# Where the last row maxima and the expert weight splits stand around the attention units of a four-layer kernel

### What does this kernel compute?

```python
def _L1_attn_ref(hidden_states, Wqkv, Wo):
    ...
    qkv = hidden_states @ Wqkv
    q = qkv[..., :nH * d].reshape(B, S, nH, d)
    k = qkv[..., nH * d:nH * d + d]
    v = qkv[..., nH * d + d:]
    scores = jnp.einsum('bqhd,bkd->bhqk', q, k) * scale
    ...
    scores = jnp.where(causal[None, None], scores + alibi[None], NEG_INF)
    probs = jax.nn.softmax(scores, axis=-1)
    attn = jnp.einsum('bhqk,bkd->bqhd', probs, v).reshape(B, S, H)
    return attn @ Wo

def _L1_ffn_ref(x, W_gate, b_gate, W_e, b_e):
    ...
    logits = x @ W_gate + b_gate
    _, top_idx = jax.lax.top_k(logits, TOP_K)
    y_all = jax.nn.relu(jnp.einsum('bsd,edh->bseh', x, W_e) + b_e)
    y = jnp.take_along_axis(y_all, top_idx[..., None], axis=2)
    return y.mean(axis=2)
```

### What was edited?

- Step 9 loses 12 groups of maxima: its five places with 3, 3, 3, 3 and 4 groups become two places with 2 each, so the projections of the second batch follow the last norm of C. The 12 groups go to the units: each unit now takes up to 5 groups (4 where a unit ends a tile's group of heads), with the fifth behind the product with V, in units 0 to 27.
- In the units the maxima rotate through three PSUM banks (0, 1, 7) in place of two, which they share there with the transposes of the attention output (turned); the score tiles use banks 4 and 5 first, and the wait for the banks of the projections' maxima moves to the third score matmul of unit 0.
- The expert weights are fetched from GpSimd's queue in place of SyncE's, from the end of the projections on. Each split of experts 0 to 5 is cut into two halves of the depth; the high half moves from VectorE to ScalarE, and the pieces stand in units 12 to 36 (before: whole splits in units 28 to 36).
- On VectorE the division of the attention output stands first in its unit.

```diff
@@ -336,35 +336,46 @@
             return 2 * units[u][0] + units[u][1]
 
         max_groups = [(tt, h) for tt in range(TT) for h in range(0, HEADS, max_heads(tt))]
-        places = [((TT, i), 2) for i in range(1, 5)] + [((TT + 1, i), 4 if i == 4 else 3) for i in range(5)]
+        places = [((TT, i), 2) for i in range(1, 5)] + [((TT + 1, 0), 2), ((TT + 1, 1), 2)]
         places += [(("p", i), 6) for i in range(len(proj[1]))]
-        places += [(("u", u, i), 1) for u in range(NU) for i in range(4)]
+        UP = 5
+        places += [(("u", u, i), 1 if i < 4 else 0 if ends(u) else 1) for u in range(NU) for i in range(UP)]
         max_at, turn_at, max_tiles = {}, {}, []
         done, late = 0, []
         for place, room in places:
             max_at[place] = max_groups[done:done + room]
             done += len(max_at[place])
             max_tiles += max_at[place]
-            turn_at[place] = [tt for tt, since in late if done - since >= 3 or since == len(max_groups)]
+            turn_at[place] = [tt for tt, since in late if done - since >= 3 or since == len(max_groups) and place[2:] == (1,)]
             late = [(tt, since) for tt, since in late if tt not in turn_at[place]]
             max_tiles += [(tt, "t") for tt in turn_at[place]]
             late += [(tt, done) for tt, h in max_at[place] if h + max_heads(tt) == HEADS]
         assert done == len(max_groups) and not late
-        p_groups = [g for i in range(len(proj[1])) for g in max_at["p", i]]
-        ring_max = Ring(S, "max", banks(0, 2), [g for g in max_tiles if g not in p_groups])
-        ring_maxp = Ring(S, "maxp", banks(2, 2) + banks(6, 2), p_groups)
-
-        def max_ring(key):
-
-            return ring_maxp if key in p_groups else ring_max
-
-        ring_sc = Ring(S, "score", banks(2, 2, 2), [(u, half) for u in range(NU) for half in range(2)])
-        ring_pv = Ring(S, "pv", banks(6, 1), range(2 * TT))
-        ring_pt = Ring(S, "pt", banks(7, 1), range(2 * TT))
-
-
         LEAD = 2
         LEAD_AT = NU - 5
+        p_groups = [g for i in range(len(proj[1])) for g in max_at["p", i]]
+        unit_tiles = []
+        for u in range(LEAD_AT):
+            for i in range(UP):
+                unit_tiles += max_at["u", u, i] + [(tt, "t") for tt in turn_at["u", u, i]]
+            unit_tiles += [("turned", group(u - 2))] if ends(u - 2) else []
+        assert not any(max_at["u", u, i] or turn_at["u", u, i] for u in range(LEAD_AT, NU) for i in range(UP))
+        ring_max = Ring(S, "max", banks(0, 2), [g for g in max_tiles if g not in p_groups and g not in unit_tiles])
+        ring_maxp = Ring(S, "maxp", banks(2, 2) + banks(6, 2), p_groups)
+        ring_u = Ring(S, "unit", banks(0, 2) + banks(7, 1), unit_tiles)
+
+        def max_ring(key):
+
+            return ring_maxp if key in p_groups else ring_u if key in ring_u.index else ring_max
+
+        ring_sc = Ring(S, "score", banks(4, 1, 2) + banks(2, 1, 2), [(u, half) for u in range(NU) for half in range(2)])
+        ring_pv = Ring(S, "pv", banks(6, 1), range(2 * TT))
+        ring_pt = Ring(S, "pt", banks(7, 1), [("turned", i) for i in range(2 * TT) if ("turned", i) not in unit_tiles])
+
+        def turned(i):
+
+            return ring_u if ("turned", i) in ring_u.index else ring_pt
+
         STEPS_D = TT + 3
         ring_lead = Ring(S, "lead", banks(0, 2), [(kind, t) for kind in ("aT", "w") for t in range(LEAD)])
         tail = []
...
@@ -393,7 +404,11 @@
         NW = len(pieces) - NE
         N_EARLY = 5
         early_piece_at = {59: [0], 60: [1, 2], 62: [3], 63: [4]}
-        split_at = {28: [0], 30: [1], 32: [2], 33: [3], 35: [4], 36: [5]}
+        N_SPLIT = 6
+        high_at = {12: (0, 0), 13: (0, 1), 15: (1, 0), 16: (1, 1), 22: (2, 0), 23: (2, 1), 24: (3, 0), 25: (3, 1),
+                   31: (4, 0), 32: (4, 1), 33: (5, 0), 34: (5, 1)}
+        low_at = {14: (0, 0), 15: (0, 1), 17: (1, 0), 18: (1, 1), 27: (2, 0), 28: (2, 1), 29: (3, 0), 30: (3, 1),
+                  33: (4, 0), 34: (4, 1), 35: (5, 0), 36: (5, 1)}
 
         def stage(i):
 
...
@@ -610,20 +625,16 @@
                             sp.dma_start(dst, QK_OUT[i % 2][half][0:HD if key[0] == "k" else P]).then_inc(S(f"qk_out{i % 2}"), 16)
                         if n:
                             qk_load(mine[n - 1])
-                        if n == 1 and b:
+                        if n == 2 and b:
                             minus_max_rows(1)
                     qk_load(mine[-1])
                     if b == 0:
                         minus_max_rows(0)
-                load_piece(NW)
-                load_piece(NW + 1)
                 for tt in range(2, TT):
                     minus_max_rows(tt)
                     if tt == 4:
                         rings_p[1].wait_full(sp, ("v", 1))
                         sp.dma_start(BEB, broadcast(I["b_e"], P)).then_inc(S("b_e_in"), 16)
-            for i in range(NW + 2, NW + NE):
-                load_piece(i)
             for tt in range(TT):
                 sp.wait_ge(S("Dx_new"), tt + 1)
                 sp.dma_start(out[:, tt, :], X[:, tt, :]).then_inc(S("out"), 16)
...
@@ -656,6 +667,14 @@
                             pool.dma_start(L16[32 * g:32 * g + 32, c0:c1],
                                            lora_dram[part][half][:, at_col:at_col + c1 - c0]).then_inc(S(f"lora_in16_{part}"), 16)
                         at_col += c1 - c0
+
+            rings_p[1].wait_full(pool, ("v", 1))
+            for i in range(NW, NW + NE):
+                name, src, n, _ = pieces[i]
+                slot, loaded, _, previous = stage(i)
+                if previous is not None:
+                    pool.wait_ge(S("piece"), previous + 1)
+                pool.dma_start(slot[:, 0:n], src).then_inc(loaded, 16)
 
 
         @block.scalar
...
@@ -867,16 +897,13 @@
                     ring_sc.wait_full(act, key)
                     nc.scalar.activation(PT4[:, u % 2, 2 * half:2 * half + 2, :], ring_sc.at(key),
                                          ACT.Exp).then_inc(ring_sc.free(key), 1)
-                for i in range(4):
-                    minus_max_all(("u", u, i))
+                    for i in ((0, 1), (2, 3, 4))[half]:
+                        minus_max_all(("u", u, i))
+                if u in high_at:
+                    expert_high(*high_at[u])
                 if u == LEAD_AT:
                     for t in range(LEAD):
                         a_high(t)
-
-            def expert_high(e):
-                slot, loaded, count, _ = stage(NW + e)
-                act.wait_ge(loaded, 16 * count)
-                high(EW[e][0], slot.rearrange("p (k d) -> p k d", k=KC), WSCALE, S("expert_high_act"))
 
             deviation("C", "y", 0, EPS * WSCALE ** 2)
             a_high(LEAD)
...
@@ -884,7 +911,8 @@
             deviation("C", "y", 1, EPS * WSCALE ** 2)
             t_high("D", 0, ring_tail, ("TD", 0))
             deviation("D", "x", 1, EPS)
-            expert_high(NE - 2)
+            for k in range(2):
+                expert_high(NE - 2, k)
             for s in range(LEAD + 1, STEPS_D):
                 if s < TT:
                     a_high(s)
...
@@ -1259,20 +1276,21 @@
 
                 ring_pv.wait_full(dve, i)
                 if i >= 2:
-                    ring_pt.wait_full(dve, i - 2)
+                    turned(i - 2).wait_full(dve, ("turned", i - 2))
                 V.tensor_copy(OT[:, i % 2, :], ring_pv.at(i)).then_inc(ring_pv.free(i), 1)
 
             def divide(i):
 
                 tt, G = i // 2, i % 2
-                ring_pt.wait_full(dve, i)
-                pt = ring_pt.at(i).rearrange("p (c d) -> p c d", d=32)
+                key = ("turned", i)
+                turned(i).wait_full(dve, key)
+                pt = turned(i).at(key).rearrange("p (c d) -> p c d", d=32)
                 V.reciprocal(RDEN[:, i % 2, :].rearrange("p (c a) -> p c a", a=1), pt[:, :, HD:HD + 1]).then_inc(S("rden"), 1)
                 dve.wait_ge(S("rden"), i + 1)
                 o_ = ATTN[:, tt, 256 * G:256 * G + 256].rearrange("p (g n d) -> p n g d", g=4, n=4)
                 V.tensor_tensor(o_, pt[:, :, 0:HD].rearrange("p (n g) d -> p n g d", n=4),
                                 RDEN[:, i % 2, :].rearrange("p (n g a) -> p n g a", n=4, a=1).to_broadcast([P, 4, 4, HD]),
-                                ALU.mult).then_inc(ring_pt.free(i), 1)
+                                ALU.mult).then_inc(turned(i).free(key), 1)
 
             def a_low(tt):
                 cols_ = slice(P * tt, P * tt + P)
...
@@ -1296,16 +1314,15 @@
                 if u == LEAD_AT + 1:
                     for t in range(LEAD):
                         a_low(t)
+                if ends(u - 3):
+                    divide(group(u - 3))
                 row_maxima(("u", u, 0))
                 if ends(u - 2):
                     sums(group(u - 2))
-                row_maxima(("u", u, 1))
-                row_maxima(("u", u, 2))
-                if ends(u - 3):
```

(66 more changed lines are left out.)

### Where does the old version spend its time?

The page is one execution under the profiler, slowest core; times in us unless marked ns, Lnnn a source line. Parts: engine busy times, 40 slices in busy tenths (PEclk is TensorE's granted clock), DMA queues, the critical chain, the costliest instruction groups (busy, mean ns, idle before and its releaser), DMA issues.

```text
span 804.8 us, 10565 instructions
## 1 busy us (share of the span) xinstructions
PE 737.0 (92%) x4046; PEld 346.2 (43%) x4046; DVE 608.3 (76%) x1071; ACT 418.9 (52%) x575; POOL 10.0 (1%) x26
## 2 busy tenths in 40 slices
PE   0678999999999999999679999999899999999996
PEld 0333444444444555555445344333235444444442
DVE  7989989999976666635879677667958787666866
ACT  6989999999986211111102444544563333222322
POOL 1120000000000000000000000000000000000000
PEclk9989999999999999999869899999999999999999
DMA  9782212311543102017025702000440000000000
GB/s 315 205 213 96 71 66 78 105 54 53 151 140 119 66 1 29 1 46 117 0 28 97 172 2 107 2 1 1 158 158 1 1 14 14 13 1 14 14 14 26
DMA packets 23241, 55.59 MB, mean 69 GB/s; under 512 B 4456, under 2 KB 11944, under 8 KB 21048
## 3 DMA queue, kind: packets, MB, share of 16 engines
q1 hardware_dynamic: 22456, 51.89, 22.6%
q0 software_dynamic: 736, 3.03, 1.3%
HBM read 49.38 MB, written 5.54 MB: 68 GB/s over the span
## 4 chain that ended last, share of the span: by engine, by line
PE 81%; DVE 10%; ACT 6%; issue 2%; DMA 1%; SPq 0%; DVEq 0%; ACTq 0%
PE psum L1423 45%; PE psum L1647 9%; PE psum L1729 4%; PE psum L1606 4%; ACT arena L682 4%; PE psum L1570 3%; DVE arena L1199 3%; PE psum L1714 3%; PE psum L1689 3%; PE psum L1414 2%; PE psum L1607 1%; PE psum L1716 1%; DVE arena L1263 1%; PE psum L1737 1%; PE psum L1452 1%
## 5 line engine op out<-in xcount | busy, mean ns | idle before, releaser
L1423 PE MATMUL psum<-arena 128*128 128x512 f16 (+3 forms) x1984 | 383.2, 351 | 1.7 <-DVE arena L965 1.7
L1423 PEld LDWEIGHTS psum<-arena 128*128 128x128 f16 x1984 | 177.5, 98 | 201.8 <-DVE arena L1000 2.2
L682 ACT ACTIVATE arena<-arena 128x1024 f32<-128x1024 f32 x174 | 171.7, 1059 | 5.6 <-DVE arena L983 5.4
L1199 DVE TENSOR_REDUCE arena<-psum 128x1 f32<-128x512 f32 (+3 forms) x176 | 107.7, 638 | 42.1 <-PE psum L1607 40.5
L868 ACT ACTIVATE arena<-psum 128x1024 f32<-128x1024 f32 x80 | 80.4, 1022 | 77.7 <-PE psum L1716 39.8
L668 ACT ACTIVATE arena<-psum 128x512 f16<-128x512 f32 (+1 forms) x74 | 39.8, 564 | 124.6 <-PE psum L1414 53.1
L965 DVE SCALAR_TENSOR_TENSOR arena<-psum,arena 128x512 f16<-128x512 f32 (+1 forms) x74 | 46.0, 642 | 69.9 <-ACT arena L668 69.9
L1606 PE MATMUL psum<-arena 80*128 80x128 f16 (+3 forms) x256 | 72.3, 322 | 9.6 <-DVE arena L1199 7.7
L910 ACT ACTIVATE arena<-arena 128x512 f32<-128x512 f32 x64 | 45.5, 720 | 61.1 <-DVE arena L1346 60.9
L1647 PE MATMUL psum<-arena 128*128 128x512 f16 (+1 forms) x370 | 74.0, 351 | 0.0
L1714 PE MATMUL psum<-arena 80*128 80x512 f16 x160 | 60.3, 398 | 2.5 <-DVE arena L1199 2.1
(11 more groups left out here) (105 smaller groups left out, 655.5 us busy)
## 6 DMA issues: line engine op xcount, KB each, us to landing
arena<-in_w_e SPq DMA_DIRECT2D x8, 1024.0 KB, 5.0
arena<-in_codes_gu SPq DMA_DIRECT2D x14, 512.0 KB, 5.0
arena<-in_codes_attn SPq DMA_DIRECT2D x8, 512.0 KB, 9.9
arena<-in_x SPq DMA_DIRECT2D x4, 1024.0 KB, 7.4
arena<-q_half SPq DMA_DIRECT2D x32, 128.0 KB, 4.6
arena<-in_codes_down SPq DMA_DIRECT2D x7, 512.0 KB, 4.8
arena<-in_scales_down SPq DMA_DIRECT2D x14, 256.0 KB
q_half<-arena SPq DMA_DIRECT2D x16, 128.0 KB, 1.9
```

The source lines that it names most:

```text
L682: nc.scalar.activation(WB[n % 8], WB[n % 8], ACT.Prelu, bias=bias, scale=scale, alpha=slope).then_inc(S("line"), 1)
L1199: V.tensor_reduce(MX[:, tt, h:h + g], ring.at(key)[:, 0:g * w].rearrange("p (g w) -> p g w", g=g), AX_X, ALU.max).then_inc(ring.free(key), 1)
L1423: ins = mm(dst, l, r, start=(i == 0), stop=(i == len(pairs) - 1))
```

### How long did it take before?

| | |
|---|---|
| median of 3 runs | 803.51 us (802.58 to 805.01) |
| the profiled execution's own time, and its span | 806.59 us, 804.8 us |
| mean granted TensorE clock | 0.971 of full speed |
| TensorE matmuls busy | 737.0 us (92%) |
| VectorE busy | 608.3 us (76%) |
| ScalarE busy | 418.9 us (52%) |
| GpSimd busy | 10.0 us (1%) |
| chain that ended last, by engine | PE 81%, DVE 10%, ACT 6%, issue 2%, DMA 1% |

### What was expected?

The prediction took TensorE as the limit in the units with maxima and in everything behind the late units. Its terms, -9 + 4 + 1 - 2 + 3 - 5 = -8 us, gave 795.5 us, range 787.5 to 801.5.

### Did it help?

Faster: a run takes 2.6% less time than it did.

The changed kernel takes 783.95 us (median of 4 runs, 782.8 to 784.43) against 804.26 us: ratio 0.9735, 95% interval 0.9688 to 0.9781, or 20.3 us less. The forecast was 795.5 us, with 787.5 as its lower bound. The profiled execution took 783.9 us, its span is 782.1 us (before: 804.8), so the trace has 22.7 us to place; the mean granted clock rose from 0.971 to 0.979. That is 2.4 us more than the medians differ by: the profiled execution of the kernel before was itself 2.3 us above its median, and in which stretch that excess lies is not known.

What follows compares the result with a forecast made beforehand.

Steps and rivals of the forecast that it cites:

- the attention units: Units with maxima: TensorE is the limit, but five groups a unit bring VectorE close to the pace; +3 us.
- some waits: Units with maxima: what a third bank removes, given no size of its own within the +3 us.
- Moving 12 groups into the units: Units with maxima: twelve groups of 0.64 us and two experts' low halves load VectorE with about 12 us more.
- The start of the projections: Between the last norm of C and the second batch's projections: 12 groups leave, projections start about 9 us earlier.
- The clock over the first projections: First projections: low clock over about 10 us of dense matmuls loses some 4 us; wider groups made there add 1.
- The join of projections and units: Between projections and units: banks 4 and 5 scored first and the wait for the projections' maxima moved; -2 us.
- The late units (28 to 39): Late units: six high splits leave VectorE, three low ones come earlier, ScalarE gains about 4 us; -5 us.

### Why was the prediction wrong?

The change made the kernel 20.3 us faster (803.5 to 804.3 us before, 783.95 after); the forecast was 8 us faster, with a range that ended at 787.5. The direction was right, the size was not. The main cause of the gain is the third PSUM bank for the tiles of maxima in the 40 attention units (scores, exponentials and a product with V each; 28 or 29 of them also make groups of scores of which VectorE only takes row maxima): with it alone (and the division of the attention output moved to the front of VectorE's unit, which goes with it) the kernel took 792.89 us, 11.3 us less than before, and without it, the division still in front, the changed kernel took 796.68 us, 12.7 us more.

**The step that failed: the attention units.** The prediction took the units with maxima as bound by TensorE, reading it as busy for 116.0 of 121.9 us, and let the third bank remove "some waits" without a size; with 12 more groups and VectorE fuller it came to 3 us more. They became 5.5 us shorter from the product with V of unit 0 to that of unit 27 (111.3 to 105.8 us). The busy figure was misread. With the third bank alone the same 720 or so matmuls were busy for 100.4 us in place of 105.4, at the same full clock: a score matmul of 512 columns is 0.38 us long in the rows, but the next one starts 0.22 us behind it where there is no gap, so each gap adds up to 0.16 us of busy time, and TensorE's busy time shrank along with the gaps. The Trainium skill, "Perfetto Trace Analysis", section Identifying the Most-Contended Engine, says that matmul busy time is a poor measure of how near TensorE is to its limit, because matmuls are pipelined; these windows agree (105.4 and 100.4 us for the same work). What had the information was the wait of the weight loads for VectorE's row maxima: 15.7 us in 37 waits before, 8.1 us in 14 after, 2.4 us in 4 with the third bank alone, and 33.2 us in 60 in the changed kernel on two banks. Each was under 2 us long, VectorE was busy for only 71% of the stretch before (79.3 of 111.3 us), and neither engine was the limit: the handover of two banks was. The Trainium skill, "Perfetto Trace Analysis", section Matmuls, advises to let independent groups of matmuls rotate through different banks so that emptying one overlaps the next; here two banks were such a rotation already, and the third was worth 10 us more.

**One part of that step was right in kind.** Moving 12 groups into the units does cost time there: 4.4 us with two banks and 3.4 us with three. The pieces of the expert splits cost 1.2 us more among them. Against these stood the bank's 10.2 us, to which the sum had given no term of its own: 3.4 + 1.2 - 10.2 gives about the 5.5 us less.

**The start of the projections: right.** 12 groups were to leave the stretch between the norm and the projections and bring them 9 us forward; it was 8.9 us.

**The clock over the first projections: right in kind, too large.** TensorE still sat idle in the norm (4.24 us before, 3.51 us after), the clock still fell there, and the low stretch moved onto the projections (0.50 from 406 to 414 us). With it and with the heavier groups there, +5 was forecast; from the first projection matmul to the first score, with the wait between them taken off (2.14 us before, none after), it is 26.7 against 23.7 us, so +3. How much of that is the clock and how much the groups was not separated. The full clock came back at about 415 us, where before, under the maxima, it took until 419.5.

**The join of projections and units: right in kind, too small.** TensorE's wait there for the last row maxima of the projections was priced at 2 us, and it was 2.1 us. Unit 0's product with V moved 5.6 us closer to the end of the projections: 2.1 us of wait, and 3.5 us because behind that wait the clock stood at 0.50 for 6.7 us, and after the change it did not fall. The prediction did not ask what a wait does to the clock behind it. With the old order of banks and the old wait put back, the changed kernel took 786.5 us, 2.5 us more, with a wait of 1.66 us and about 3 us of scores at half clock.

**The late units (28 to 39): right size by luck, wrong reason.** 5 us were forecast, 5.7 us came, and the forecast gave them to the expert splits being cut and moved off VectorE. With the old splits and fetches put back the kernel took 781.39 us, 2.6 us less than with the new ones, and its late units were as short (32.55 against 32.53 us). What had made them long was one chain: VectorE entered the splits late, behind maxima that ran into unit 28, then waited 1.66 us for weights, TensorE waited 2.27 us behind it, and the clock fell to half for about 7 us (0.52 from 580 to 586 us, 0.87 in the 4 us behind). Either of two other parts broke it: with the moved groups alone the late units took 31.8 us, with the third bank alone 33.9 us, against 38.2 us. With the bank alone the same waits were there, but shorter (0.94 us for weights, 1.55 us of TensorE), and the clock did not fall. So this gain belongs to no single part, and the gains of single parts must not be added: 11.3 us for the bank alone and 7.7 us for the moved groups alone both contain it.

The gain was 12.3 us larger than forecast. In the traces the difference is made up of 8.5 us in the units, 3.6 at the join, 2 over the projections and 0.7 in the late units, all on the same side; that is 14.8 us, less the 2.4 us by which the two traces differ more than the medians.

What stays open: 1.2 us of the 2.6 us that the old splits save are seen in the units, where a piece of 1.22 us on VectorE delays a division and with it a bank; the rest arose where the clock came back earlier, and whether the splits or the execution at hand decided that was not tested. Each stretch is read from one execution of a kernel, so differences of a few tenths of a microsecond between them carry little.

### What carries over to other kernels?

Where two engines hand PSUM tiles to each other and neither is busy all the time, count the short waits of the one for the other's release by number and total, and try one more bank before taking work away. Don't take a TensorE that is busy for 95% of a stretch as its limit: compare what the same matmuls take where they run without gaps. When pricing a wait of about 2 us on TensorE, allow for a low clock behind it (at the join 3.5 us on top of 2.1 us; elsewhere nothing), and test parts of a change alone before giving each a share, since several may cure the same stall.

### What did the runs show of the hardware?

- From the join on, a wait of TensorE of 1.7 to 2.3 us was followed in five places by a granted clock of half speed: about 7 us of it behind 2.14 us (in the kernel before, and again with the third bank alone), about 7 us behind 2.27 us, and some 3 us behind 1.66 us twice. A wait of 1.55 us, in the late units with the third bank alone, was not: the clock stayed at 1.00. Nor was one of 1.72 us at 78.25 us in the kernel before (1.00 in the 6.75 us behind it), so the length of the wait alone does not decide. Nor were many shorter ones: in the 119.5 us of units 0 to 27 of the changed kernel on two banks, with 60 waits of the weight loads (33.2 us in total) and none of the matmuls' own over 1.3 us, the clock was 1.00. What sets the length of the low stretch, and why 1.66 us did it and 1.72 us did not, stays open. The Trainium skill, "TensorE: Matmul & The Clock Gate", section Wait — 56ns, not 53.3ns?, gives start-to-start times of 512-column matmuls of about 427 ns at the lower level and 216 ns at the upper. The scores here came every 0.43 us behind the wait and every 0.22 us elsewhere, which agrees. The wait of 1.72 us and the window behind it:

```profile
78.25 2.10 PE L1423 MATMUL psum<-arena 128*128 128x512 f16 x9 [1.72 <-DVE arena L965]
```
```profile
78.25:85.00 6.75, 6.75 (x32) 3.09 (x33) 6.05 (x7) 6.75 (x10) 0.00 (x0) 1.00 0.32 105
```

- The low stretch after the norm was shorter with the projections in it than with maxima alone: it lasted from about 406 to 419.5 us over maxima and from about 404.5 to 414.5 us over projections. In all eight traces it took 14 to 17 us in the three with maxima there and 7 to 10 us in the five with projections, where it ended between 412 and 414.6 us. So a microsecond or so of a comparison can come from this alone.
